# Pairwise attention over 33 fields on one core: the second group of rows turned alone, signs made before the first turn, score rows ordered by half, another bank for the last layer three

**Profiler page.** How to read it: one execution, slowest core, us unless ns; L and a number is a source line. 1 busy time by engine, 2 the same in 40 slices (tenths; PEclk the granted TensorE clock), 3 DMA queues, 4 the chain that set the end, 5 groups by cost and what they waited for, 6 DMA issues and landing times.

```text
span 607.5 us, 24776 instructions
## 1 busy us (share of the span) xinstructions
PE 591.5 (97%) x10754; PEld 401.6 (66%) x10754; DVE 567.9 (93%) x793; ACT 504.0 (83%) x1068; POOL 235.6 (39%) x215
## 2 busy tenths in 40 slices
PE   7999999999989999999999999999899999999887
PEld 5555555556669899555567789655467777556456
DVE  5699999999989999999999999999999999999963
ACT  2889899889988878889999878898899878887841
POOL 6688878864323333444423333443100122021010
PEclk9999999999999999999999999999999999999999
DMA  3212311151341113100071111200030011510250
GB/s 96 55 40 93 92 33 41 37 29 21 22 30 22 38 30 30 15 21 15 20 29 26 35 35 30 20 19 2 3 12 13 14 19 18 12 19 14 10 25 8
DMA packets 70189, 17.36 MB, mean 29 GB/s; under 512 B 66289, under 2 KB 67329, under 8 KB 70082
## 3 DMA queue, kind: packets, MB, share of 16 engines
q1 hardware_dynamic: 63634, 6.53, 13.9%
q0 software_dynamic: 4256, 8.68, 6.5%
q10 hardware_dynamic: 2192, 0.57, 0.5%
HBM read 13.84 MB, written 1.92 MB: 26 GB/s over the span
## 4 chain that ended last, share of the span: by engine, by line
PE 80%; DVE 10%; issue 3%; DMA 3%; ACT 2%; POOL 1%; SPq 1%; DVEq 0%; ACTq 0%
PE x_ps L578 63%; PE s_ps L606 7%; DVE inner L903 4%; PE m_ps L658 4%; DVE fm L916 4%; ACT rel L836 2%; PE s_ps L599 2%; PE m_ps L650 1%; DMA band_scratch<-attn 1%; PE s_ps L734 1%; PE x_ps L734 1%; DVE attn_out L1006 1%; POOL rows L473 1%; DMA idx_in<-in_ids 0%; DVE pooled L999 0%
## 5 line engine op out<-in xcount | busy, mean ns | idle before, releaser
L836 ACT ACTIVATE rel<-x_ps,shift,size 128x264 f32<-128x264 f32 x1024 | 489.1, 587 | 73.2 <-PE x_ps L578 60.1
L578 PE MATMUL x_ps<-inner,attn_w_t 128*32 128x264 f32 x8192 | 486.6, 387 | 7.4 <-DVE inner L903 5.4
L578 PEld LDWEIGHTS x_ps<-inner,attn_w_t 128*32 128x32 f32 x8192 | 299.1, 110 | 160.0 <-DVE inner L903 11.7
L903 DVE TENSOR_TENSOR inner<-e_t 128x1056 f32<-128x1056 f32 x256 | 314.0, 1266 | 0.7 <-PE x_ps L578 0.5
L473 POOL DMA_INDIRECT rows<-in_table,idx x128 | 163.0, 1273 | 194.3 <-PE s_ps L606 158.8
L916 DVE SCALAR_TENSOR_TENSOR fm<-rel,turn_sign 128x528 f32<-128x528 f32 x228 | 172.2, 783 | 14.9 <-ACT rel L836 11.3
L501 POOL TENSOR_TENSOR band<-band 128x192 f32<-128x192 f32 (+2 forms) x39 | 32.0, 820 | 114.5 <-DMA band<-band_scratch 114.0
L606 PE MATMUL s_ps<-fm,diag 128*32 128x264 f32 x912 | 75.7, 386 | 0.0
L606 PEld LDWEIGHTS s_ps<-fm,diag 128*32 128x32 f32 x912 | 34.9, 110 | 16.2
L658 PE MATMUL m_ps<-band,rows 128*32 128x132 f32 x896 | 35.5, 276 | 0.0
L658 PEld LDWEIGHTS m_ps<-band,rows 128*32 128x32 f32 x896 | 31.1, 109 | 3.6
(11 more groups left out here) (86 smaller groups left out, 128.7 us busy)
## 6 DMA issues: line engine op xcount, KB each, us to landing
band<-band_scratch SPq DMA_DIRECT2D x128, 18.4 KB, 1.8
rows<-in_table,idx POOLq DMA_INDIRECT x128, 3.0
band_scratch<-attn SPq DMA_DIRECT2D x32, 32.0 KB
band_scratch<-rows SPq DMA_DIRECT2D x1, 784.0 KB, 3.5
w<-in_W_top ACTq DMA_DIRECT2D x2, 256.0 KB, 3.8
w<-in_W_top SPq DMA_DIRECT2D x1, 512.0 KB
band_scratch<-attn SPq DMA_DIRECT2D x32, 1.0 KB
band<-band_scratch SPq DMA_DIRECT2D x24, 12.2 KB, 1.9
```

The lines of the kernel that those rows point to most:

```text
L578: mm = pe.matmul(strip(x_ps[:, 2 * a + p, 0:HALF], c), strip_of(attn_w_t, 2 * p + c % 2), inner[:, slot, h, PAIR_ROWS * a + c // 2, :], st ...
L836: act.activation(rel[:, n % 2, a, p, h, :], x_ps[:, 2 * a + p, 0:HALF], ACT.Relu, bias=shift[:, p, c:c + 1], scale=size[:, p, c:c + 1]).th ...
L903: dve.tensor_tensor(inner[:, n % 2, h, :, :].rearrange("p q (i k) -> p q i k", k=HALF_HOPS), flat(e, at, [[P * WIDE, P], [WIDE, QUADS], [1 ...
```

**Old kernel.**

- median of 3 runs: 608.61 us (608.36 to 609.79)
- profiled execution: 609.33 us, span 607.5, mean granted clock 0.997
- busy share: PE 97%, DVE 93%, ACT 83%, POOL 39%
- chain that ended last: PE 80%, DVE 10%, issue 3%, DMA 3%, ACT 2%, POOL 1%
- costliest lines, busy us: ACT L836 489.1; PE L578 486.6; DVE L903 314.0; DVE L916 172.2; POOL L473 163.0

**Task.**

```python
row, col = np.triu_indices(33, k=1)
inner = e[:, row] * e[:, col]                          # [512, 528, 128]
fm = relu(einsum('bpd,ad->bpa', inner, attn_W) + attn_b)
scores = einsum('ba,bpa->bp', gnn_feature, fm)
attn = softmax(scores, axis=1)
attn_output = einsum('bp,bpd->bd', attn, inner) * 100.0
z = concatenate([gnn_feature, attn_output], axis=1)
h = concatenate([z, gnn_feature], axis=1)
h = maximum(h @ W_top1 + b_top1, 0.0)
h = maximum(h @ W_top2 + b_top2, 0.0)
y = h @ W_top3
```

**Patch.** Group 1 is turned alone, with a semaphore of its own for its gather, and groups 2 and 3 are turned between the products of step 0 and those of step 1; VectorE copies them in two parts. Signs and the first diagonal are made before VectorE waits for the first turn. Scores stand by half: strip 2h + a in place of 2a + h, so that half h fills 64 neighbouring partitions. The exchange between halves is then two copies of 64 partitions, and a stage's stores are 4 transfers of 64 partitions. The bank of layer three for part T3 is bank 0 of `x_ps`, and its matmuls don't wait for `y_ready`.

```diff
 FIRST_WRAPS = {4: (2, 3), 9: (4, 5), 14: (6, 7)}
-OPENING = 2
+OPENING = 3
 LAST_FIELDS_AT = 18
...
         first_gathered = sem("first_gathered")
+        second_gathered = sem("second_gathered")
         last_gathered = [sem(f"last_gathered{i}") for i in range(2)]
...
         pool_per_tile = pool_per_set * (POOL_N // 2 + 1)
-        bands_per_stage = 16 * 2 * SIDES * DUOS
+        bands_per_stage = 16 * 2 * SIDES
         bands_before_last = bands_per_stage * FINAL_STAGE
...
             n = MLP_PARTS[part][1] - MLP_PARTS[part][0]
-            return x_ps[0:1, 1, 0:n]
+            return x_ps[0:1, 0 if part == T3 else 1, 0:n]
...
             for store in (store_main, store_turned_around):
-                for a in range(DUOS):
-                    for h in range(SIDES):
-                        at = 32 * (SIDES * a + h)
-                        store(queue, REGION_ROWS * r + 32 * a, attn[at:at + 32, r, :], h, 32, band_stored)
+                for h in range(SIDES):
+                    store(queue, REGION_ROWS * r, attn[REGION_ROWS * h:REGION_ROWS * (h + 1), r, :], h, REGION_ROWS,
+                          band_stored)
...
             gather_rows(0, 0, first_gathered)
-            for g in range(1, FIRST_RUN):
+            gather_rows(0, 1, second_gathered)
+            for g in range(2, FIRST_RUN):
                 gather_group(0, g)
...
                             for h in range(SIDES):
-                                mm = pe.matmul(strip(s_ps[:, r, 0:HALF], SIDES * a + h), diag[:, m % REGION, a, p, :],
+                                mm = pe.matmul(strip(s_ps[:, r, 0:HALF], DUOS * h + a), diag[:, m % REGION, a, p, :],
                                                rel[:, n % 2, a, p, h, :], start=m % REGION == 0 and p == 0,
...
                         for h in range(SIDES):
-                            mm = pe.matmul(strip(s_ps[:, r, 0:HALF], SIDES * a + h), diag[:, m % REGION, a, 0, :],
+                            mm = pe.matmul(strip(s_ps[:, r, 0:HALF], DUOS * h + a), diag[:, m % REGION, a, 0, :],
                                            fm[:, n % 2, a, h, :], start=m % REGION == 0, stop=n + 1 in STAGE_END,
...
+            def turn_second():
+
+                pe.wait_ge(second_gathered, 16)
+                pe.wait_ge(turn_copied, 1)
+                turn_group(0, 0, 1).then_inc(turned, 1)
+
             def turn_opening_rest():
-                pe.wait_ge(gathered[0][0], 16 * (CHUNK - 1))
-                pe.wait_ge(turn_copied, 1)
-                for g in range(1, CHUNK):
+                pe.wait_ge(gathered[0][0], 16 * (CHUNK - 2))
+                pe.wait_ge(turn_copied, 2)
+                for g in range(2, CHUNK):
                     mm = turn_group(0, 0, g)
...
                     pe.wait_ge(gathered[t % BUFFERS][c], 16 * CHUNK * (t // BUFFERS + 1)
-                               - (16 if t == BUFFERS and c == 0 else 0))
+                               - (32 if t == BUFFERS and c == 0 else 0))
                     for g in range(CHUNK * c, CHUNK * c + CHUNK):
...
                 pe.wait_ge(h2_ready, C2 * (part + 1))
-                if part > T2:
+                if part == T01:
                     pe.wait_ge(y_ready, part)
...
             gnn_layer(3)
-            turn_opening_rest()
+            turn_second()
             pe.wait_ge(attn_w_loaded, 16)
...
                 pair_products(n)
+                if n == 0:
+                    turn_opening_rest()
                 if n > 0:
...
-                for c in range(STRIPS):
-                    o = STRIP * (c ^ 1)
-                    dve.tensor_copy(to[STRIP * c:STRIP * c + STRIP, 0:1], of[o:o + STRIP, 0:1]).then_inc(done, 1)
+                for h in range(SIDES):
+                    at, o = REGION_ROWS * h, REGION_ROWS * (1 - h)
+                    dve.tensor_copy(to[at:at + REGION_ROWS, 0:1], of[o:o + REGION_ROWS, 0:1]).then_inc(done, 1)
...
                 from_other_half(other_max, own_max, other_max_ready)
-                dve.wait_ge(other_max_ready, STRIPS * (stage + 1))
+                dve.wait_ge(other_max_ready, SIDES * (stage + 1))
                 dve.tensor_tensor(neg_max[:, 0:1], own_max[:, 0:1], other_max[:, 0:1], ALU.min).then_inc(max_ready, 1)
...
                 from_other_half(other_sum, own_sum, other_sum_ready)
-                dve.wait_ge(other_sum_ready, STRIPS * (stage + 1))
+                dve.wait_ge(other_sum_ready, SIDES * (stage + 1))
                 dve.tensor_tensor(exp_sum[:, 0:1], own_sum[:, 0:1], other_sum[:, 0:1], ALU.add).then_inc(sum_ready, 1)
...
                                       flat(ident[:, :], PAIR_ROWS * (LATE_M - REGION),
-                                           [[P, P], [32, SIDES], [32 * SIDES, DUOS], [1, PAIR_ROWS * (STEPS - LATE_M)]]),
+                                           [[P, P], [REGION_ROWS, SIDES], [32, DUOS], [1, PAIR_ROWS * (STEPS - LATE_M)]]),
                                       inv_sum[:, 0:1], SCALE, ALU.mult, ALU.mult).then_inc(late_pick_ready, 1)
...
             take_shifts(0)
-            dve.wait_ge(turned, 1)
-            dve.tensor_copy(last_field(0), m_ps[:, 1, 0:P])
-            copy_both(0, 0, 0, 1, 1).then_inc(turn_copied, 1)
-            dve.wait_ge(turn_copied, 1)
-            product(0)
-            copy_both(0, 1, 0, CHUNK - 1, 2).then_inc(turn_copied, 1)
-            dve.wait_ge(turn_copied, 2)
-            product(1)
             take_half_signs(0)
...
             set_diag(0)
+            dve.wait_ge(turned, 1)
+            dve.tensor_copy(last_field(0), m_ps[:, 1, 0:P])
+            copy_both(0, 0, 0, 1, 1).then_inc(turn_copied, 1)
+            dve.wait_ge(turn_copied, 1)
+            product(0)
+            copy_both(0, 1, 0, 1, 2).then_inc(turn_copied, 1)
+            dve.wait_ge(turn_copied, 2)
+            product(1)
+            copy_both(0, 2, 0, CHUNK - 2, 3).then_inc(turn_copied, 1)
+            dve.wait_ge(turn_copied, 3)
...
                 t, s = divmod(n, STEPS)
```

**Predicted.** TensorE bounds the kernel, VectorE nearly as full, so VectorE savings count only where TensorE waits next. Opening 2.7, main loop 2.9, tail 0.7 and layer three 0.7 make 7.0; 609.33 less 7.0 gives 602.3 us, range 601.4 to 603.3.

**Effect.** Run time went down by 0.77%.

The changed kernel took 603.34 us (median of 9 runs, 600.13 to 605.85), the kernel before 608.00 beside it (9 runs); the ratio is 0.9923, 95% interval 0.9894 to 0.9951. In another set of runs (each set has runs of the kernel before beside it) the pair gave 604.10 against 608.75, ratio 0.9925 [0.9897, 0.9953]. So the change is worth some 4.6 us. The forecast was 602.3, with a sum of 7.0 taken from a profiled execution of 609.33; the measured time lies at the upper end of its own range, 601.4 to 603.3. The total came out near; one term of it, the opening, did not.

A forecast was written before the change was run, and what follows sets the result against it.

The forecast's parts named there:

- Opening, 2.7 saved: Kernel start: TensorE's first product at 11.5 us and steps 0 and 1 done at 19.3, not 21.99; bounds 1.0 to 3.0.
- some 1.5 from the start and the rest from the clock: Steps 0 and 1: of 2.7 to 2.8 us, 1.5 by starting earlier, the rest from full clock less the turns.
- TensorE may wait 0 to 0.4; I take 0.1: Opening: TensorE's expected wait in us for the sixteenth gather, asked for 2.8 earlier with about 1 us of slack.
- The estimate of 30.9: Opening: the time in us at which the sixteenth gather, issued at 28.36, was taken to land.
- Copies, 2.9 saved: Main loop, first seven stages: two copies of 64 partitions at 145 ns each shorten TensorE's waits; bounds 0 to 4.1 us.
- Open stage, 0.7: Tail, eighth softmax stage: the cheaper exchange takes 0.68 us from TensorE's wait at 574.53.
- Ninth stage, nothing: Tail, late rows: its own copies save another 0.68 us, but the slower chain through the open stage's stores decides.
- Stores, no change: Tail: four transfers of 64 rows land as late as eight of 32, 11.5 us from first store to load.
- The rule of joining small transfers: Tail stores: by the skill's rule larger transfers land earlier, sum 0.65 us lower; as a rival, chance 0.11.
- Layer three, 0.7: Kernel end: with its own bank the last part's matmuls start 0.71 us sooner; bounds 0.5 to 0.75.
- the clock falls all the same: Rival, opening: TensorE's clock still drops to half after idling, costing about 1.7 us, so 604.0 us; chance 0.14.

The follow-up runs named there:

- the opening alone: The kernel before with only the new opening (group 1 turned alone, signs made first); 607.93 us against 607.49, ratio 1.0002.
- halves: The kernel before with only the order by half: score strips, two copies of 64 partitions, four stores of 64 rows; 603.96 us against 607.49, ratio 0.9926.
- eight stores: The kernel before with strips and two copies by half, but each stage stored by eight transfers of 32 rows; 603.09 us, ratio 0.9921.
- bank: The kernel before with only the bank of the last layer three changed; one run with a profile, 606.71 us.
- before with the later turn: The kernel before with only the turn of chunks 2 and 3 (groups 9 to 16) moved one step later; 607.75 us against 608.75, ratio 0.9984.
- the four copies: The changed kernel with four copies of 32 partitions instead of two of 64, strips and stores still by half; 609.02 us against before's 609.03, ratio 0.9990.

**Why the prediction was right, and where it was not.**

**Opening, 2.7 saved: wrong.** Measured 0.0: the first maximum came 0.06 later in the pair of profiles, and the opening alone gave a ratio of 1.0002. Two things in that step failed.
First, "some 1.5 from the start and the rest from the clock": the 3.0 us at half clock were taken for a property of the old opening. They were a property of that execution. Four other traces with the old opening (halves, eight stores, bank, before with the later turn) ran it at 1.00, and their step 2 starts at 21.25 to 21.42; in the profiled one it is 23.41. TensorE's idle time there was 1.47, 1.70, 2.21 and 1.63, so behind 2.21 the clock stayed up where it fell behind 2.11. With the new opening seven traces have step 2 at 20.47 to 21.23. The means are 21.33 and 20.93: the change itself saves 0.4. The start came at 11.23 to 11.99, not at 11.5, against 12.5 to 12.7 in the undisturbed old one; the turn of groups 2 and 3, now between the two steps, takes back 0.44.
Second, "TensorE may wait 0 to 0.4; I take 0.1" for the sixteenth gather. It waited 1.46 to 2.05 in the five traces that have the new opening and the old place of the turn. One half of that is the gather's start. The premise was that GpSimd waits for scores and so comes earlier when TensorE does. It waited in that one execution, where TensorE was 2 us late; in the others it issues one gather behind the other without a pause, and starting TensorE earlier, or freeing its queue, moves nothing. The other half is the landing. The estimate of 30.9 took 2.56 us for it; in the seven traces where TensorE waited for this gather it took 3.07 to 4.12. With 2.56 the wait of 2.05 would have been some 0.5 (worked out: 28.15 + 2.56, against 30.27, when TensorE was free). So even the 0.4 doesn't reach the first maximum: at the full clock and with the old place of the turn it starts at 86.11, 87.30 and 87.94 with the old opening and at 87.05 to 88.39 with the new one.

**Copies, 2.9 saved: right.** 148 ns and not 290. The gaps between the maxima shrank, in order, by 0.63, 0.32, 0.61, 0.34, 0.49, 0.08 and 0.70 (0.64 is taken off the second gap, where the pause inside a step went from 1.70 to 1.06 us); the prediction's terms are 0.34, 0.34, 0.48, 0.45, 0.68, 0 and 0.63. Sum 3.17 against 2.92. The pair flatters the first gap: it was 69.08 before and 68.65 to 68.78 in the four other traces with four copies. By the medians of the five traces with four copies and the seven with two the gaps shrank by 0.26, 0.35, 0.49, 0.35, 0.47, 0.20 and 0.70, in sum 2.8. The sixth gave 0.2 and not 0, which the earlier trace rows doesn't explain; the fifth gave 0.2 less than predicted, as the wait at the tile's end stayed.

**Open stage, 0.7: right.** The wait went from 2.07 to 1.40, the piece up to the ninth maximum by 0.69. What the prediction missed is what hangs on that wait. Behind 2.07 us of idle time the clock fell in the profiles of the opening alone, the bank alone, before with the later turn, and the four copies; behind 1.40 in none of seven. Over all repeated runs, a granted clock below 1.0 stands in 51 of 87 runs of kernels with the wait of 2.07 and in 8 of 39 with 1.40. A fall costs 1.69 us (5.46 less 3.77). The difference of the shares, 0.38, times 1.69 is some 0.6 us; it is worked out, not tested by itself. It doesn't explain what the copies gave beyond 3.6, as the kernel with four copies was below 1.0 in only 3 of its 12 runs.
The Trainium skill (TensorE: Matmul & The Clock Gate, "What's actually happening") says of a kernel's start that the same kernel meets a different number of slow matmuls from run to run; these runs agree for the opening, where one of five traces with the old one fell, and show the same 570 us later.

**Ninth stage, nothing: too low.** The prediction gave the ninth stage's own exchanges no part in the sum, because the chain through the open stage's stores would decide. But TensorE itself waited for the late rows' pick, 0.70 to 1.05 us in all five traces with four copies; with two it waited 0.30 in one trace and not at all in six. Part of that goes back where the open stage's bands land late: in four of these seven TensorE then waited 0.51 to 1.99 for their fold. From the ninth maximum to the end (0.72 added where the bank is the new one) the medians are 23.36 with four copies and 22.61 with two, 0.7 apart, but the ranges overlap (22.81 to 23.69 and 21.92 to 23.85). So this is the likelier rest of what the copies gave, and not shown by itself.

**Stores, no change: right, against the pair of profiles.** That pair (11.51, 10.55) by itself would have settled it wrongly, and in it the earlier landing did count: from the scores at 583.28 and 578.84 to the late pools at 596.07 and 590.45 it took 1.18 less, 0.70 for the pick and 0.47 for the fold. The rule of joining small transfers, which the Trainium skill gives (DMA: Bandwidth & Descriptors, "Rules for kernel authors"), did not show here: eight stores landed in 10.03 to 12.14 us, four in 10.55 to 12.30.

**Layer three, 0.7: right** (0.72).

**Sum.** 2.9 + 0.7 + 0.7 = 4.3 of the 7.0 were real, against 4.6 measured; the ninth stage and the clock can hold the rest. The other 2.7 was never there, and that the forecast is only 1.0 off is in part luck: the profiled execution of before, 609.33, had the fall in it and lay 1.3 above the median of 608.00, so the sum was taken from a base that was too high. Of the rival "the clock falls all the same" it is known that 3 of the 9 runs were below 1.0, not where it fell in them. Their median is 605.5, that of the others 602.2; this is 3.3, twice what a fall costs, so noise or something else adds to it. That 602.2 is the forecast is chance, as the forecast holds an opening that gave nothing.

**What to carry to other kernels.**

A slow stretch in one profiled execution is a term of the sum only if it is in the other executions too: compare the profile's clock and time with those of more runs, and look for other places with the same idle time where the same fall could land. When work at the start is pulled ahead, ask for each feeder whether it waits for the consumer or runs at its own pace; a feeder that was seen to wait may have done so only because the consumer was slow in that run. One landing time is not a price either: 2.56 us in the row that was read, 3.07 to 4.12 where it mattered. An early start pays only if each meeting point behind it moves as well: here a table entry that put one turn a step later gave 2 us in the traces.

**What was not expected of the hardware.**

- The clock's fall behind some 2.1 us of TensorE idle time is a matter of the execution: in a kernel with two such places it came at the one (before), at the other (bank alone), or (granted clock 1.0 in 15 of 51 runs of the kernel before) at neither. In 3 of the 51 it was 0.994 and not 0.997; none of these has a trace.
- The indirect gathers are issued 1.25 us apart, but some take up to 2.03 instead of 0.95, and the sixteenth landed 3.07 to 4.12 after its start in seven traces and early enough for no wait in an eighth; so its arrival moves by more than a microsecond between executions.
- In the middle of one step near 171 to 175 us TensorE stands still in every trace for a time that nothing in the profile ends ("issue"): 0.51 to 2.53 us, with 57 of 64 records in the row. Its cause is open, and it alone makes 1.5 us of difference between two profiles of the same kernel (1.06 and 2.53).
